# Tables in seven parts with ScalarE casting, p and q stored by chunks, the search's lanes by products, and the first node stage beside its gathers

## The diff under test

Search: the second level is no longer gathered. GpSimd writes the bounds of all pairs into `bounds`, VectorE makes of them a one-hot of the lane that holds each bound, and TensorE's products with it pick the lane's 64 samples. Starts and keys are then handled in three chunks of column blocks. The first layer's node stage is placed among the search's steps, and its copy of x goes from GpSimd to VectorE. Table: `planes_of` works in seven parts, with both casts on ScalarE; TensorE waits for each part singly. p and q are stored chunk by chunk of the node stage. In the first edge pass the last of the six one-hot pieces goes from VectorE to ScalarE, as relu(1 - |number - lane|).

```diff
 SP
+            def planes_out(l):
+                with sp.Fori(0, NCH) as j:
+                    wait_alone(sp, plane_steps, l * (NCH * 4) + j * 4 + 4)
...
             def layer(l, first):
-                wait_alone(sp, q_ready, l + 1)
-                sp.dma_start(p_d.rearrange("b p k -> p b k"), p_all.rearrange("p (b k) -> p b k", b=NB)).then_inc(pq_out, 16)
-                sp.dma_start(table(q_d), w3).then_inc(pq_out, 16)
-                wait_alone(sp, pq_out, l * 32 + 32)
-                wait_alone(sp, tab_ready, l * 2 + 1)
+                if not first:
+                    planes_out(l)
...
-                wait_alone(sp, xd_ready, l + 1)
+                wait_alone(sp, rows_ready, l * (2 * NG) + 2 * NG)
                 sp.dma_start(table(xd_d), w3).then_inc(xd_out, 16)
 GpSimd
-            pool.wait_ge(samples_out, 16)
-            pool.wait_ge(run_ready, 1)
-            for i, cs in enumerate(CHUNKS):
-                for c in cs:
-                    gather(L2[:, c * C:(c + 1) * C], g2_d, runs_i[:, c:c + 1], level2_in[i])
+            pool.wait_ge(turned, len(SORT_T) * 16)
+            for rb in range(NB):
+                op = nc.gpsimd.iota(bounds.bitcast(I32).rearrange("p (c r) -> p c r", r=NB)[:, :, rb], [[1 << 14, NC1]],
+                                    base=KEY_BIT + (rb << 21), channel_multiplier=0)
+            op.then_inc(bounds_ready, 1)
             pool.wait_ge(sorted_out, 16)
             for i, cs in enumerate(CHUNKS):
-                pool.wait_ge(run2_ready, i + 1)
+                pool.wait_ge(run2_ready, 2 + i)
+                for j, c in enumerate(cs):
+                    gather(slots[i][:, j * C:(j + 1) * C], sorted_d, run2_i[:, c:c + 1], level3_in[i])
+            for i, cs in enumerate(CHUNKS):
+                pool.wait_ge(start_ready, i + 1)
                 for c in cs:
-                    gather(L3[:, c * C:(c + 1) * C], sorted_d, run2_i[:, c:c + 1], level3_in[i])
-            pool.wait_ge(start_ready, 1)
-            for c in range(NB):
-                gather(keys[:, c * S:(c + 1) * S], sorted_flat, start_i[:, c:c + 1], keys_in)
+                    if c < NB:
+                        gather(keys[:, c * S:(c + 1) * S], sorted_flat, start_i[:, c:c + 1], keys_in[i])
 ScalarE
+            def casts(k, where):
+                for i in range(NG + 1):
+                    if i < NG:
+                        a, b = PARTS[i]
+                        wait_alone(act, rows_ready, value(act, k * NG + i + 1))
+                        nc.scalar.copy(plane(0, i), work[:, a:b]).then_inc(high_cast, 1)
+                    if i:
+                        wait_alone(act, rest_ready, value(act, k * NG + i))
+                        nc.scalar.copy(plane(1, i - 1), rest_of(where, i - 1)).then_inc(mid_cast, 1)
...
+                def last_one_hots(R, late):
...
+                    nc.scalar.activation(apart, rb[:, lo:hi], ACT.Abs, bias=minus_p[:, 0:1]).then_inc(apart_ready, 1)
...
+                    nc.scalar.activation(oh1[:, lo:hi], apart, ACT.Relu, bias=1.0, scale=-1.0,
+                                         saturate=False).then_inc(last_made, 1)
...
                     if late:
                         sigmoid(value(act, n - 1))
                     if first:
+                        last_one_hots(R, late)
                         turned_one_hots(t)
 TensorE
+            for i, cs in enumerate(ROUND2):
+                pe.wait_ge(run_found, i + 1)
...
+                    mm = pe.matmul(banks[4 * (i % 2) + j // 7][0:NB, at:at + C + 1], bounds[:, c * NB:(c + 1) * NB], g2x,
+                                   start=True, stop=True)
...
+                def table_part(g, late):
+                    if not late:
+                        wait_alone(pe, tab_ready, value(pe, layer * (2 * NG) + g + 1))
 VectorE
-            st.done(v.tensor_tensor(c1, smp[0:NB, :].unsqueeze(1).to_broadcast([NB, NC1, P]),
-                                    thr.unsqueeze(2).to_broadcast([NB, NC1, P]), ALU.is_lt))
...
+                st.done(v.tensor_scalar(above[i % 2][:, 0:b - a], bounds[:, a:b], lane_before[:, 0:1], None, ALU.is_gt))
+                st.wait(dve)
+                v.scalar_tensor_tensor(bounds[:, a:b], bounds[:, a:b], A[0][:, F - 1:F], above[i % 2][:, 0:b - a], ALU.is_le,
+                                       ALU.mult).then_inc(run_found, 1)
...
+            def planes_of(k, where, make=None):
+                if make is None:
+                    dve.sem_inc(rows_ready, NG)
+                for i in range(NG + 2):
+                    if i < NG and make is not None:
+                        make(i)
+                    if 1 <= i <= NG:
+                        a, b = PARTS[i - 1]
+                        wait_alone(dve, high_cast, value(dve, k * NG + i))
...
+                        v.tensor_tensor(rest_of(where, i - 1), work[:, a:b], plane(0, i - 1), ALU.subtract).then_inc(rest_ready, 1)
+                    if i >= 2:
+                        wait_alone(dve, mid_cast, value(dve, k * NG + i - 1))
+                        v.tensor_tensor(plane(2, i - 2), rest_of(where, i - 2), plane(1, i - 2),
+                                        ALU.subtract).then_inc(tab_ready, 1)
...
+            layer_weights(0)
+            nodes_of(0, True, range(0, 2))
+            level3(0)
+            nodes_of(0, True, range(2, 3))
+            level3(1)
+            nodes_of(0, True, range(3, 4))
+            level3(2)
...
             pieces(st)
             dve.sem_inc(pos_ready, 1)
+            nodes_of(0, True, range(4, NCH // 2))
...
+            planes_of(0, "first")
             dve.wait_ge(xcolT_ps, 1)
...
-                    make(("ort", 2), R, (turn_one_hots, value(dve, R * NT)) if late else None)
                     if late:
                         masks(value(dve, R - 1), value(dve, R - 1))
```

More of the change, by code:

```diff
@@ L72, in gnn_kernel @@
     LAST = [b for a, b in PIECES]
+    PARTS = [(2 * CUTS[g] * C, min(2 * CUTS[g + 1], NB) * C) for g in range(NG)]
     SHARES = {NG - 1: 2}
@@ L82, in gnn_kernel @@
     KINDS = list(MADE)
+    LAST_MADE = KINDS[-1]
+    NV = len(KINDS) - 1
     ROUNDS = -(-(E // S + NB) // XP)
     SLOW = ROUNDS * NB
+    NC1 = NB + 1
+    CHUNKS = [range(c, min(c + 33, NC1)) for c in range(0, NC1, 33)]
+    ROUND2 = [range(c, min(c + 28, NC1)) for c in range(0, NC1, 28)]
+    LO_PARTS = [(cs[0] * S, min(cs[-1] + 1, NB) * S) for cs in CHUNKS] + [(MS, TS)]
+    LO_STORES = 2 * len(CHUNKS) + 1
     LANES = max(n for n in range(1, P + 1) if E % n == 0)
@@ L162, in gnn_kernel @@
         rbase = take(1, I32)
+        lo_x, inv_x = take(XP * S, I32), take(XP * S)
+        PER = len(CHUNKS[0]) * C
+        cmp2 = total[0:NB, fields_at:fields_at + PER // 2].bitcast(BF16)
+        assert fields_at + PER // 2 <= small[0]
         assert small[0] <= NB * C
[L165 to L169, removed]
+        slots = [mask_all[0:NB, 0:PER], mask_all[0:NB, PER:2 * PER], tab_f[0:NB, TS:TS + PER]]
+        keys = tab_f[0:NB, 0:TS]
         keys_i = keys.bitcast(I32)
-        lo_i = tab_f[0:NB, 0:TS].bitcast(I32)
-        invalid = oh[0][0:NB, :].bitcast(BF16)[:, 0:TS]
-        rlo = oh[1][0:NB, :].bitcast(BF16)[:, 0:TS]
+        lo_i = extra[0:NB, 0:MS].bitcast(I32)
+        bounds = planes[:, 0:NC1 * NB]
+        above = [extra[:].bitcast(BF16)[:, i * 28 * NB:(i + 1) * 28 * NB] for i in range(2)]
         lo8 = mask_all[0:NB, :].bitcast(U8)[:, 0:TS + MS]
+        invalid = mask_all[0:NB, :].bitcast(U8)[:, TS + MS:TS + 2 * MS]
+        assert (TS + 2 * MS) // 4 <= NB * TT and 2 * PER <= NB * TT
         rb = work[:].bitcast(U8)[:, 0:TS + MS]
+        apart_at = (TS + MS) // 4 + 512
+        apart = work[:].bitcast(BF16)[:, 2 * apart_at:2 * apart_at + (CUTS[PIECES[2][1]] - CUTS[PIECES[2][0]]) * P]
         yv_at = OHW // 4
@@ L196, in gnn_kernel, with rest_of, plane @@
         pf = extra[:, 2688:2688 + 2 * CB * C].rearrange("p (s n) -> p s n", s=2)
-        resid_p, resid_x = extra[:, 0:NB * C], planes[:, 0:NB * C]
+        e_all = extra[:, 0:NB * C]
+        rests = {"first": extra, "edges": mask_all, "segments": planes}
+        def rest_of(where, i):
+            a, b = PARTS[i]
+            return rests[where][:, i % 3 * 1024:i % 3 * 1024 + b - a]
+        def plane(pl, i):
+            a, b = PARTS[i]
+            return tab[:, pl * NB * C + a:pl * NB * C + b]
         wcat = sb("wcat", [C, P])
@@ L704, in layer @@
             def layer(l, first):
[L705 to L712, removed]
+                if not first:
+                    wait_alone(pool, layer_w, l + 1)
+                    with pool.Fori(0, NCH // 2) as j:
+                        c0 = pool.snap(j * 2)
+                        H = pool.snap((l * NCH + c0) * 2)
+                        for s in range(2):
+                            pool.wait_ge(xT_ps, H + 2 * s + 2)
+                            nc.gpsimd.tensor_copy(xs[:, s, :], x_cur[:, bass.ds((c0 + s) * (CB * C), CB * C)]).then_inc(xs_ready, 1)
```

(143 more changed lines are left out.)

295 lines of the change are left out of this document (136 added, 159 removed).

## What the kernel has to compute

```python
for l in range(3):                                     # row = src, col = dst
    f1 = relu(x[row] @ nb_W[l] + nb_b[l]); f2 = relu(x[col] @ self_W[l] + self_b[l])
    h = relu(concat([f1, f2], 1) @ att1_W[l] + att1_b[l])
    mask = clip(sigmoid((h @ att2_W[l] + att2_b[l])[:, 0]) * 1.5 - 0.45, 0, 1)
    d = clip((segment_sum(mask, row) + 1e-6) ** -0.5, 0, 10)
    x = segment_sum((mask * d[row] * d[col])[:, None] * x[col], row)
    out = out + x
y = layernorm(x0 + out)
h = segment_sum(y[col] * (deg[row] ** -0.5 * deg[col] ** -0.5)[:, None], row) @ weight + bias
return layernorm(y + relu(h))
```

## The kernel as it stood

| what | value |
| --- | --- |
| time, median of 3 | 10558.67 us |
| profiled execution's own time | 10557.76 us |
| its span | 10555.8 us |
| PE, PEld busy | 8414.4 us (80%), 7547.9 us (72%) |
| DVE, ACT, POOL busy | 8176.5 us (77%), 2744.8 us (26%), 4535.6 us (43%) |
| sort ends, first edge lookup of TensorE, first segment lookup | 915.6, 1516.73, 3414.80 us |
| mean granted clock of TensorE | 0.918 of full speed |

### Profiler output for the unedited kernel

How to read it: one execution, slowest core, us unless ns; L and a number is a source line. 1 busy time by engine, 2 the same in 40 slices (tenths; PEclk the granted TensorE clock), 3 DMA queues, 4 the chain that set the end, 5 groups by cost and what they waited for, 6 DMA issues and landing times. The chain is left out here.

```text
span 10555.8 us, 718911 instructions
## 1 busy us (share of the span) xinstructions
PE 8414.4 (80%) x288474; PEld 7547.9 (72%) x288474; DVE 8176.5 (77%) x13852; ACT 2744.8 (26%) x5816; POOL 4535.6 (43%) x4893
## 2 busy tenths in 40 slices
PE   0110048888887999979998999979999899969996
PEld 0110037777776888869998888869999788858885
DVE  9995068888888777777777777767777777787775
ACT  0110024444443333310000333310000333323332
POOL 0003711111111888711111888811111788858883
PEclk9755579999998999999999999989999999989997
DMA  1000137777775555557776555547776555545552
GB/s 26 0 0 16 19 100 223 222 223 222 220 222 184 160 161 161 140 157 212 212 213 191 160 161 159 156 138 212 212 212 200 155 161 160 160 115 161 159 161 72
DMA packets 1006558, 1635.93 MB, mean 155 GB/s; under 512 B 260806, under 2 KB 745388, under 8 KB 1005996
## 3 DMA queue, kind: packets, MB, share of 16 engines
q1 hardware_dynamic: 952200, 1581.31, 50.8%
q0 software_dynamic: 54272, 53.46, 2.5%
HBM read 1348.02 MB, written 286.27 MB: 155 GB/s over the span
## 5 line engine op out<-in xcount | busy, mean ns | idle before, releaser
L911 PE MATMUL bank<-tab,extra 128*64 128x64 bf16 x201684 | 3986.5, 197 | 439.3 <-DVEq L1410 180.7
L911 PEld LDWEIGHTS bank<-tab,extra 128*64 128x64 fp8e4 x201684 | 3565.3, 112 | 928.9 <-issue 870.1
L689 POOL TENSOR_TENSOR planes<-planes 128x448 f32<-128x448 f32 (+1 forms) x2744 | 2614.5, 965 | 556.9 <-DVE planes L1573 501.6
L621 POOL DMA_INDIRECT xg<-q_table,ixb x588 | 648.2, 1102 | 3668.2 <-ACT ixb L761 3423.1
L1009 PE MATMUL bank<-planes,extra 128*128 128x192 bf16 x19992 | 2100.1, 247 | 42.1 <-POOL planes L689 11.2
L797 ACT CAST bank<-planes 128x448 f32<-128x448 bf16 (+1 forms) x2744 | 1514.9, 552 | 2357.0 <-DVE planes L1566 2351.0
L1566 DVE TENSOR_TENSOR planes<-bank,mask_all 128x448 f32<-128x448 f32 (+2 forms) x2744 | 1699.2, 619 | 226.0 <-PE bank L911 144.6
L1573 DVE TENSOR_TENSOR planes<-planes,bank 128x448 f32<-128x448 f32 (+1 forms) x2744 | 1726.2, 629 | 126.6 <-ACT bank L797 126.6
L1445 DVE SCALAR_TENSOR_TENSOR extra<-bank,a2w 128x448 f32<-128x448 f32 (+1 forms) x2058 | 1299.4, 639 | 579.1 <-PE bank L934 509.0
L1009 PEld LDWEIGHTS bank<-planes,extra 128*128 128x128 fp8e4 x19992 | 1586.7, 96 | 174.8 <-issue 40.6
L934 PE MATMUL bank<-plb,extra 128*128 128x64 bf16 x44982 | 1606.7, 194 | 6.7 <-issue 6.6
(11 more groups left out here) (217 smaller groups left out, 4302.2 us busy)
## 6 DMA issues: line engine op xcount, KB each, us to landing
extra<-one_hots SPq DMA_DIRECT2D x1372, 368.0 KB, 3.2
extra<-one_hots SPq DMA_DIRECT2D x2156, 224.0 KB, 3.6
extra<-one_hots SPq DMA_DIRECT2D x588, 192.0 KB, 2.4
one_hots<-extra SPq DMA_DIRECT2D x490, 224.0 KB, 2.0
one_hots<-extra SPq DMA_DIRECT2D x294, 368.0 KB, 3.0
work<-slot_rows_cols SPq DMA_DIRECT2D x196, 368.0 KB, 4.6
work<-slot_rows_cols SPq DMA_DIRECT2D x294, 224.0 KB, 4.0
work<-slot_rows_cols SPq DMA_DIRECT2D x98, 192.0 KB
```

Source lines behind the costliest of these rows:

```text
L621: nc.gpsimd.indirect_dma_start(out=to, out_offset=None, in_=table_d, in_offset=bass.IndirectOffsetOnAxis(ap=index, axis=0)).then_inc(done, 16)
L689: nc.gpsimd.tensor_tensor(tiles(yrl[:, 2, a * C:b * C]), tiles(yrl[:, 1, a * C:b * C]), upper[:, 1, a:b, :], ALU.subtract).then_inc(low_re ...
L911: mm = pe.matmul(bank[half * S:(half + 1) * S, i * C:(i + 1) * C], oct_[:, k * P + half * S:k * P + (half + 1) * S], tab[:, at:at + C], st ...
```

## On the chip

The kernel now needs 3.2% less time.

The changed kernel took 10217.98 us (median of 4 runs, 10215.68 to 10221.83) beside 10558.35 us for the kernel before on the same chip: ratio 0.9678, 95% interval 0.9661 to 0.9695. The spans of the two profiled executions, 10555.8 and 10215.4 us, differ by 340.4 us.

| stretch | before, us | after, us | shorter by |
| --- | --- | --- | --- |
| start to the first lookup | 1516.7 | 1273.4 | 243.4 |
| first edge pass, to its reciprocal | 1869.3 | 1805.6 | 63.7 |
| first segment pass, to the next weights | 1087.3 | 1093.8 | -6.5 |
| layer two, node stage and edge pass | 1311.6 | 1280.4 | 31.1 |
| layer two, segment pass | 1091.7 | 1097.9 | -6.2 |

The account below looks back on a forecast made before the run. It took GpSimd's serial gathers to bound set-up, store-bound loads layers two and three, and nearly full VectorE the first edge pass: 220 + 48 + 39 = 307 us saved, so 10251 us; predicted 10250 us, range 10160 to 10340.

Parts of the forecast that it names:

- set-up: Work before TensorE starts the first edge pass: claimed 220 us shorter in all.
- The second level of the search off GpSimd: Set-up: 99 middle-level gathers go to TensorE, about 126 us saved, less 15 us for gathers slowed by VectorE.
- What stands between the last gather and the first lookup: Set-up, keys landed to TensorE's start: 171 us, about 60 us staying as the node stage moves under gathers; 111 us saved.
- Layers two and three: One-hot loads wait for the store of p and q; storing by chunks saves about 24 us in each, 48 us.
- The first edge pass: VectorE loses a 1.15 us one-hot in each of 98 row blocks; counted at 0.4 us a block, 39 us.
- The segment passes: The four segment tables gain nothing: scaled rows are complete later, so the store the extra rows wait for starts later.
- The strongest way to slower: Set-up: all 201 remaining search gathers meet VectorE at 3.07 us, adding 422 us, giving 10673 us; slower had chance 0.04.
- The sum of 307 us: Total claimed saving: set-up 220, layers two and three 48, first edge pass 39; forecast time 10251 us.

## Review

### Why the prediction was right, and which of its terms were off

The main cause of the 340 us is the set-up: TensorE's first lookup came 243.4 us earlier, at 1273.35 instead of 1516.73. GpSimd's gathers, issued one after another, are the chain there: 99 of them went, and the first node stage now runs beside the rest. With 99 useless gathers added to the changed kernel the first lookup came 129.1 us later, 1.30 us for each; with the node stage put behind the gathers and the fields again it came 120.0 us later, more than the 73 us that this stage took before, because the changed stage is 120 us long when nothing hides it. What the table in seven parts is worth in the set-up by itself was not tested.

- **The second level of the search off GpSimd, forecast at 126 us less 15 us for gathers that VectorE holds up (111 us).** Right: the gathers of the set-up end 112.7 us earlier (1231.48 against 1344.15). That it came so near is partly luck, for the forecast's terms were off both ways. In the trace of before the second level took 130.6 us; the 201 gathers that are left were busy 22.1 us longer than the same 201 before (222.2 against 200.1 us); a wait of 7 us ahead of the gathers of keys is gone; and the first gather starts 2.7 us later. The forecast took its 15 us from a gather that met a compare. The loss came from the fields, which now run by chunks beside the gathers: eleven gathers that meet them took 19.2 us more than 0.97 us each. Compares held up gathers for 5 us before and after, and the node stage costs 1.5 us.
- **What stands between the last gather and the first lookup, forecast to fall from 171 to 60 us (111 us).** Mis-sized: it fell from 172.6 to 41.9 us (131 us). The 60 us that were to stay had no breakdown; what stayed is 5.0 us of the last chunk's fields, which already begin beside the last gathers, 15.7 us to the end of the table, and 21.2 us of loads, slow round and first one-hots.
- **Layers two and three, forecast at 48 us.** The forecast let the loads of one-hots wait for the store of p and q, and gave each layer 24 us without a sum. They gained 31.1 and 25.7 us, 56.8 in all. With p and q stored whole at the end of the node stage again, and the loads waiting for the landing, they lost 25.2 and 23.6 us, so the cause that was named holds. GpSimd's gathers from q wait for the same store and came 17.8 us later in that run; their share was not separated. The other 8 us were not taken apart.
- **The first edge pass, forecast at 39 us.** Mis-sized: 63.7 us. The forecast took 0.4 us a row block, though the two instants that it named, the ends of the one-hot and of the sigmoid, lie 0.63 us apart and it gave no reason for the rest; the commonest block fell by 0.46 us, from 18.34 to 17.88. The rest comes with the blocks over 18.9 us, in which TensorE's granted clock is lower: 38 of 97 before, 22 after. With the one-hot alone back on VectorE the pass took 57.7 us more, its commonest block 18.34 us, and 35 blocks were long; in every run with the one-hot on ScalarE it was 22 to 24. The forecast had no term for the clock. Why the clock falls more seldom when ScalarE makes the one-hot was not shown.
- **The segment passes, forecast to gain nothing because the extra rows' store starts later.** Mis-sized: the later store was seen and put at nothing, and the four lost 25.3 us. The store that waits for all seven parts went 18.1 us after the reciprocal instead of 8.0 in layer two, and it holds up two things: the one-hot loads issued behind it (TensorE began at 36.3 us instead of 29.0) and GpSimd's gathers of the extra rows. With the loads issued ahead of the store alone 14.2 us came back; with the scaled rows of all parts made before the first part is split, the store went at 8.4 us and the passes got 36.5 us shorter, 11.2 less than before the change.
- **The strongest way to slower, every remaining gather at 3.07 us.** It did not come: the gathers beside the node stage's own operations took 0.97 to 1.23 us, and only 14 of the 201 took over 1.25. With the node stage taken from beside them they were busy for 220.7 us instead of 222.2.

The sum of 307 us was 33 us short: set-up +23 (its two halves of 111 us make 222, and the forecast wrote 220), first pass +25, layers two and three +9, segment passes -25 and the last stretch +2 make 34 in rounded terms. So the mechanisms that were named held, and the gains were put too low; that the sum came within 33 us is in part luck, since 25 us lost in the segment passes hid as much of 59 us that the other terms were short.

### What to carry to other kernels

Find the engine whose instructions follow one another and wait for no other engine, and price what you take from it or put beside it by its rows: here 99 gathers were worth 1.30 us each, and a node stage that takes 120 us in the open cost 1.5 beside them. When a table is handed over in parts, look at everything that still waits for the whole, above all a store with loads behind it in the same issuing order; making the rows first and splitting them after gave back 36 us. And a stage that is hidden may grow unseen: it counts again as soon as what hides it goes.

### What the runs showed of the hardware

One VectorE instruction can hold a gather of GpSimd for its whole length, while others do not hold it at all. In the kernel before a gather that began 0.13 us after a compare of 2.36 us with two inputs from SBUF took 3.07 us, and the next one, beside the reduction of 2.35 us that followed, took 0.97. In the kernel after, the field operations did it; this is the timeline of VectorE and of GpSimd in three places:

```profile
1145.28 2.36 DVE L1533 TENSOR_TENSOR mask_all<-extra,total 98x2112 uint8<-98x2112 int32 x1
1147.67 1.26 DVE L1536 TENSOR_SCALAR extra<-tab 98x2112 int32<-98x2112 int32 x1
...
1145.66 3.38 POOL L669 DMA_INDIRECT tab<-sorted_keys,total  x1 [0.30 <-issue]
...
1152.65 2.36 DVE L1542 SCALAR_TENSOR_TENSOR mask_all<-mask_all,extra 98x2112 uint8<-98x2112 uint8 x1
1153.04 2.82 POOL L669 DMA_INDIRECT tab<-sorted_keys,total  x1 [0.30 <-issue]
...
1223.03 2.01 POOL L669 DMA_INDIRECT tab<-sorted_keys,total  x1 [0.30 <-issue]
1224.23 2.29 DVE L1533 TENSOR_TENSOR mask_all<-extra,total 98x2048 uint8<-98x2048 int32 x1
```

Either kind of operation holds a gather by itself. The gather at 1153.04 met one operation with two inputs, and ended 0.84 us after it. The gather at 1223.03 began 0.06 us after an operation of 1.23 us with one input (L1531, at 1222.97) and ended at 1225.04, 0.84 us after it; the operation with two inputs that began at 1224.23, with the gather under way, did not hold it further. The gather at 1145.66 met one of each and ended at 1149.04, 0.11 us after the second; at 0.84 us after the first alone it would have been done by 1148.5, so both held it. The Trainium skill's page "SBUF — State Buffer", section "Who interferes with whom", has VectorE and GpSimd share a pair of ports that is locked for a whole instruction, by an instruction with two SBUF inputs against a GpSimd instruction that reads SBUF, and on this chip never by a reduction; the rows of the compare and of the reduction agree (a gather here reads its indices from `total` in SBUF). The same section reports a probe in which `tensor_tensor` did not stall transfers of GpSimd; the compare is a `tensor_tensor`, and here it did. The operation of 1.23 us has one input, and the rule on two inputs does not explain its hold.

TensorE's granted clock over the node stage was 0.92 of full speed in the kernel before, and 1.00 (the level of 2.4 GHz) in its pairs of 9.05 us. With the stage moved behind the fields it was 0.73, with idle stretches of 4.7 to 4.8 us in every pair, and 0.50 (the level of 1.2 GHz) in the 5 us behind such a stretch (1255.3 to 1260.3). Seven transposes there took 1.7 us instead of 0.95, so the late copy of x cost its wait and the slower work behind it.
